# A two-layer transformer stack on one core: the stores of the attention sums move from SyncE's DMA queue to GpSimd's, whose attention program is unrolled, with values staged three pairs ahead

### What is the reference?

```python
# _L0_attn_ref, 16 heads of 8, T = 1024, causal
logits = jnp.einsum('bhqd,bhkd->bhqk', q, k) * scale
logits = jnp.where(causal_mask, neg, logits)
logits = logits - jnp.max(logits, axis=axis, keepdims=True)
e = jnp.exp(logits)
attn = e / jnp.sum(e, axis=axis, keepdims=True)
out = jnp.einsum('bhqk,bhkd->bhqd', attn, v)

# _L1_attn_ref, 16 heads of 8, no mask
score = jnp.einsum('bhqd,bhkd->bhqk', q, k) / np.sqrt(HEAD_DIM).astype(np.float32)
weights = jax.nn.softmax(score, axis=-1)
context = jnp.einsum('bhqk,bhkd->bhqd', weights, v)

# reference
x = x + _layernorm(_L0_attn_ref(_layernorm(x, axis=-1), ...), axis=-1)
x = x + _layernorm(_L0_ffn_ref(_layernorm(x, axis=-1), ...), axis=-1)
x = x + _layernorm(_L1_attn_ref(_layernorm(x, axis=-1), ...), axis=-1)
x = x + _layernorm(_L1_ffn_ref(_layernorm(x, axis=-1), ...), axis=-1)
```

### What was edited?

The function that stores a pair's sums leaves SyncE's program and comes into GpSimd's. GpSimd's loops over pairs are written out. The values of a pair are staged three pairs ahead, behind a store, and no longer four, and the two steps of the denominators shift by one place in the group of four pairs. The signals that tell that a store has landed lose their initial credit.

```diff
--- before.py
+++ after.py
@@ -282,7 +282,7 @@
                 s.exp_done = signal(f"{name}_exp_done", s.n_blocks, 4)
                 s.pv_done = signal(f"{name}_pv_done", TB, 4)
                 s.ctx_evac = signal(f"{name}_ctx_evac", 1, RING)
-                s.ctx_stored = [signal(f"{name}_ctx_stored{u}", 4 * 16, 16) for u in range(2)]
+                s.ctx_stored = [signal(f"{name}_ctx_stored{u}", 4 * 16) for u in range(2)]
                 s.den_in = signal(f"{name}_den_in", 16)
                 s.den_rec = signal(f"{name}_den_rec")
                 s.rec_stored = signal(f"{name}_rec_stored", 16)
@@ -434,22 +434,12 @@
                         .then_inc(pj.loaded.handle, 16)
 
             def attention_dma(sp, at, parts_stored, pj):
-                def store(it, u):
-                    p = it * RING + u
-                    sp.wait_ge(at.ctx_evac.handle, at.ctx_evac.at(p, 1))
-                    for k in range(4):
-                        par, a = k // 2, k % 2
-                        dst = at.ctxT[bass.ds(p * 2 + a, 1)].rearrange("h d (j q i) -> (h d) q j i", q=2, i=P)[:, par]
-                        sp.dma_start(dst, cst[u % 2][32 * k:32 * k + DH + 1, :].rearrange("r (j i) -> r j i", i=P))\
-                            .then_inc(at.ctx_stored[u % 2].handle, 16)
-
                 sp.wait_ge(parts_stored.handle, parts_stored.at(ROUNDS, 0))
                 load_maxima(sp, at, 0, 0, 0)
                 with sp.Fori(0, PAIRS // RING - 1) as it:
                     for u in range(RING):
                         load_maxima(sp, at, it * RING + u + 1, (u + 1) % RING, (u + 1) % 2)
                         load_pair(sp, at, it + 1, u)
-                        store(it, u)
                 for u in range(RING):
                     if u < RING - 1:
                         load_maxima(sp, at, PAIRS - RING + u + 1, u + 1, (u + 1) % 2)
@@ -457,7 +447,6 @@
 
                         sp.wait_ge(at.pv_done.handle, at.pv_done.at(PAIRS - 1, TB - 2))
                         project_load(sp, pj, at, 0)
-                    store(PAIRS // RING - 1, u)
 
             with sp.Fori(0, ROUNDS - 1) as it:
                 for bb in range(RB):
@@ -528,8 +517,8 @@
             def stage_values(pool, at, evac):
 
                 pool.wait_ge(evac.handle, evac.at(ROUNDS, 0))
-                def stage(it, u):
-                    p = it * RING + u
+                def stage(p):
+                    u = p % RING
                     pool.wait_ge(at.ctx_evac.handle, at.ctx_evac.at(p, 1 - RING))
                     pool.tensor_copy(Vop[u][:, :, :, 0:DH].rearrange("k t a d -> k a t d"),
                                      Vs[:, bass.ds(p, 1)].rearrange("k p a t d -> k (p a) t d"))\
@@ -563,25 +552,31 @@
                     pool.wait_ge(at.den_rec.handle, at.den_rec.at(it, 1))
                     pool.dma_start(spread(at.rden[heads(it)]), rec[:]).then_inc(at.rec_stored.handle, 16)
 
-                def group(it, first=False, last=False):
-                    for u in range(RING):
-                        p = it * RING + u
-                        if not (last and u == RING - 1):
-                            split_maxima(p + 1, (u + 1) % 2)
-                        if u == 2 and not first:
-                            reciprocals_out(it - 1)
-                        if not last:
-                            stage(it + 1, u)
-                        if u == 0 and not first:
-                            sums_in(it - 1)
-
-                for u in range(RING):
-                    stage(0, u)
+                def store(p):
+
+                    pool.wait_ge(at.ctx_evac.handle, at.ctx_evac.at(p, 1))
+                    for k in range(4):
+                        par, a = k // 2, k % 2
+                        dst = at.ctxT[p * 2 + a].rearrange("d (j q i) -> d q j i", q=2, i=P)[:, par]
+                        pool.dma_start(dst, cst[p % 2][32 * k:32 * k + DH + 1, :].rearrange("r (j i) -> r j i", i=P))\
+                            .then_inc(at.ctx_stored[p % 2].handle, 16)
+
+                for p in range(RING):
+                    stage(p)
                 split_maxima(0, 0)
-                group(0, first=True)
-                with pool.Fori(1, PAIRS // RING - 1) as it:
-                    group(it)
-                group(PAIRS // RING - 1, last=True)
+                for p in range(PAIRS):
+                    it, u = divmod(p, RING)
+                    if p + 1 < PAIRS:
+                        split_maxima(p + 1, (p + 1) % 2)
+                    if p:
+                        store(p - 1)
+                        if p + RING - 1 < PAIRS:
+                            stage(p + RING - 1)
+                    if it and u == 1:
+                        sums_in(it - 1)
+                    if it and u == 3:
+                        reciprocals_out(it - 1)
+                store(PAIRS - 1)
                 sums_in(PAIRS // RING - 1)
                 reciprocals_out(PAIRS // RING - 1)
 
```

### What did one profiled run look like?

How to read it: one execution, slowest core, us unless ns; L and a number is a source line. 1 busy time by engine, 2 the same in 40 slices (tenths; PEclk the granted TensorE clock), 3 DMA queues, 4 the chain that set the end, 5 groups by cost and what they waited for, 6 DMA issues and landing times.

```text
span 1847.0 us, 39625 instructions
## 1 busy us (share of the span) xinstructions
PE 1513.5 (82%) x14376; PEld 626.1 (34%) x14376; DVE 1337.2 (72%) x1884; ACT 1164.6 (63%) x2355; POOL 170.2 (9%) x416
## 2 busy tenths in 40 slices
PE   3489999999987499648965699999999999966655
PEld 2244444444443344333432122222222222223423
DVE  3757777777772534564466799999999999626766
ACT  4337777777776222332222399999999999944343
POOL 4300100000010000020002000000000000000000
PEclk9669999999999589867986599999999999987878
DMA  4421111111111200041003111111111111030000
GB/s 101 139 65 36 36 37 34 35 35 36 34 34 47 55 1 1 1 67 36 0 0 52 18 29 27 29 28 29 27 30 26 30 27 30 10 84 13 23 0 23
DMA packets 104490, 62.95 MB, mean 34 GB/s; under 512 B 69600, under 2 KB 85168, under 8 KB 104336
## 3 DMA queue, kind: packets, MB, share of 16 engines
q1 hardware_dynamic: 100976, 57.46, 12.9%
q0 software_dynamic: 1616, 1.89, 0.4%
q10 hardware_dynamic: 1744, 1.45, 0.4%
HBM read 40.03 MB, written 19.92 MB: 32 GB/s over the span
## 4 chain that ended last, share of the span: by engine, by line
PE 56%; ACT 20%; DVE 13%; issue 7%; DMA 1%; ACTq 0%; SPq 0%; DVEq 0%; POOL 0%; POOLq 0%
PE bank L1156 17%; ACT Pr L677 16%; PE bank L1134 12%; PE bank L1285 4%; PE wide L1271 3%; PE bank L1271 3%; PE wide L1102 3%; DVE negm L901 3%; DVE st L818 2%; ACT cst L685 2%; DVE qk L884 2%; PE wide L1049 2%; PE bank L1083 1%; PE wide L1083 1%; DVE yl L836 1%
## 5 line engine op out<-in xcount | busy, mean ns | idle before, releaser
L901 DVE TENSOR_REDUCE negm<-wide 128x1 f32<-128x1024 f32 (+3 forms) x896 | 945.4, 1103 | 143.6 <-PE wide L1083 117.7
L677 ACT ACTIVATE Pr<-bank 128x512 f32<-128x512 f32 (+3 forms) x1792 | 893.7, 553 | 143.3 <-PE bank L1083 78.1
L1156 PE MATMUL bank<-Pr,Vop 128*32 128x256 f32 (+1 forms) x6912 | 550.7, 379 | 26.0 <-ACT cst L685 25.1
L1102 PE MATMUL wide<-Kop,Qop 48*128 48x512 bf16 (+3 forms) x1792 | 533.2, 377 | 46.8 <-DVE negm L901 39.5
L1134 PE MATMUL bank<-Qop,Kop 51*128 51x512 bf16 (+3 forms) x1984 | 544.9, 344 | 30.2 <-issue 25.0
L1134 PEld LDWEIGHTS bank<-Qop,Kop 51*128 51x128 bf16 x1984 | 139.4, 94 | 356.9 <-ACT Pr L677 261.5
L1156 PEld LDWEIGHTS bank<-Pr,Vop 128*32 128x32 f32 x6912 | 142.7, 108 | 273.3 <-issue 122.9
L1102 PEld LDWEIGHTS wide<-Kop,Qop 48*128 48x128 bf16 x1792 | 116.9, 94 | 90.5 <-DVE negm L901 66.3
L1049 PE MATMUL wide<-ident,xn 128*128 128x128 f32 x128 | 30.8, 427 | 107.0 <-DVE xn L836 107.0
L1083 PE MATMUL wide<-masks,identb 64*128 64x128 bf16 (+1 forms) x512 | 103.4, 211 | 0.0
L1083 PE MATMUL bank<-masks,identb 64*128 64x128 bf16 (+1 forms) x512 | 102.8, 206 | 0.0
(11 more groups left out here) (212 smaller groups left out, 1608.8 us busy)
## 6 DMA issues: line engine op xcount, KB each, us to landing
ctxT<-cst SPq DMA_DIRECT2D x256, 18.0 KB
scr_0q<-parts SPq DMA_DIRECT2D x4, 768.0 KB, 4.0
scr_0k<-parts SPq DMA_DIRECT2D x4, 768.0 KB, 5.3
Qop<-scr_0q SPq DMA_DIRECT2D x64, 48.0 KB
Kop<-scr_0k SPq DMA_DIRECT2D x64, 48.0 KB
scr_1q<-parts SPq DMA_DIRECT2D x64, 48.0 KB, 2.3
scr_1k<-parts SPq DMA_DIRECT2D x64, 48.0 KB, 2.3
Qop<-scr_1q SPq DMA_DIRECT2D x64, 48.0 KB
```

Of the source, the lines that this page charges most:

```text
L677: act.activation(by_head(Pr[kt % 4])[:, a, c:c + n], at.bank[e][:, 0:n], ACT.Exp)\
L901: dve.tensor_reduce(negm[u % 2][:, heads[0]:heads[-1] + 1, qt], src, AX.X, ALU.max, negate=True)\
L1102: last = pe.matmul(w[:, 0:m], Qop[u][rows, tok(qt)], Kop[u][rows, c:c + m], start=True, stop=not diag)
L1156: last = pe.matmul(pv[32 * k:32 * k + 32, lo * P:hi * P], Vop[u][:, kt, a, :], by_head(Pr[kt % 4])[:, a, c:c + (hi - lo) * P], start=kt == ...
```

### How fast was the old version?

| | |
|---|---|
| time, median of 3 runs | 1852.49 us |
| profiled execution | 1848.58 us, span 1847.0 us |
| TensorE matmul busy | 1513.5 us (82%) |
| VectorE busy | 1337.2 us (72%) |
| ScalarE busy | 1164.6 us (63%) |
| GpSimd busy | 170.2 us (9%) |
| stretch 125 to 560 us (causal attention) | TensorE 399.19, VectorE 333.59, ScalarE 325.58 us busy of 435.00; granted clock 0.98 |
| stretch 1040 to 1605 us (second attention) | TensorE 551.84, VectorE 551.68, ScalarE 541.40 us busy of 565.00; granted clock 0.99 |

### Did it help?

New time over old: 0.9894, so faster.

The changed kernel took 1828.02 us (median of 10 runs, 1822.63 to 1831.66), the kernel before 1849.88 us in the 10 runs taken beside them (1838.9 to 1862.49). The ratio is 0.9894, 95% interval 0.9868 to 0.992: about 1.1% faster. The profiled execution took 1823.87 us, its span is 1822.0 us.

What follows compares the result with a forecast made beforehand. The prediction took TensorE's causal-attention waits for maxima rows, held behind SyncE's four stores, as the limit the change removes. GpSimd's added work was off the path: 1852.5 - 19 = 1833 us, range 1817 to 1856.

Steps and rivals of the forecast that it cites:

- The wait before the first scores is the wait for the maxima rows: Causal attention: TensorE's 18.2 us in 25 waits before score matmuls, with no releaser named, read as waiting for maxima rows.
- Without the stores in front, the rows land some 3 us ahead of need: Causal pair boundary: the rows' loads go out near 453.8 and land some 3 us early, even if loads stretch 1 or 2.
- About 18, perhaps 20 us over all boundaries: Causal attention: removing the waits before the scores saves about 18 us, perhaps 20 over all 31 boundaries.
- The stores stand between the copied maxima and their rows, and that is what costs: SyncE at a causal boundary: four stores (4.07 us) are queued before the two row loads; the change takes them out.
- GpSimd pays 3 to 5 us per pair, off the path: GpSimd: four stores should cost 3 to 5 us per pair, on an engine idling 11 to 13 us of each.
- The earlier split of the maxima and the staging three pairs ahead earn nothing: GpSimd: the split already ended by 450.51 against a transpose at 453.15, and values staged three pairs ahead are still early.
- A partial gain is likelier than slower: the exponentials at the boundary may take half back: Causal boundary: softmax exponentials take back half, 1843 us; likelier than the slower case, about 1875 (slower by over 1%: 0.09).

### Why was the prediction right, and which of its steps were not?

**The main cause.** The kernel is faster because SyncE, which issues the DMAs of the attention one after another, had almost as much to issue per causal pair as the pair lasts, and TensorE could begin the next pair only when the last of it, the rows of the maxima, had landed. In the kernel before SyncE spent 7.9 us on twelve loads of the next operands (the short gaps between them counted in), 4.1 us on the four stores of the sums and 1.6 us on the two loads of the maxima rows, 13.9 us from the first load to the last row, where TensorE needs 13.93 us for a pair without such waits. One pair in the kernel before shows it (start us, us, instruction [idle before, releaser]):

```profile
459.94 0.32 SPq L402 DMA_DIRECT2D Qop<-scr_0q  x1
...
467.54 0.28 SPq L404 DMA_DIRECT2D Kop<-scr_0k  x1
468.10 4.05 SPq L443 DMA_DIRECT2D ctxT<-cst  x4
472.20 1.60 SPq L413 DMA_DIRECT2D Qop<-mst  x2
...
475.10 0.37 PE L1134 MATMUL bank<-Qop,Kop 51*128 51x512 bf16 x1 [0.30 <-issue]
```

SyncE itself could go on to the next loads only when TensorE was through with the scores of a pair, so that each held up the other. SyncE's own waits for this, between 200 and 540 us, in the kernel before and then in the changed one, show how little room it had and how much it got:

```profile
SPq L402 <- PE bank L1083: 12.2, 12, 3.2
...
SPq L402 <- PE bank L1078: 92.3, 23, 4.2
```

In the changed kernel SyncE needs 9.5 us from a pair's first load to its last row (427.11 to 436.57) and waits some 4 us of each pair.

Taking the 4.1 us of stores out of that queue cut a causal pair from 14.66 to 14.80 us (two profiles) to 13.93 (two profiles), 21 to 25 us over 29 pairs, against 21.9 us between the medians of the two kernels. With the stores alone put back into SyncE's queue the kernel took 1847.5 us, 0.999 of the time before. With four further stores added to it the time rose to 1.0474 of before, the causal pair to 17.89 us, and SyncE waited for nothing in the same stretch.

**The step: The wait before the first scores is the wait for the maxima rows.** Right. The profile named no releaser for it. It showed 18.2 us in 25 such waits; they vanished with the change, came back when the stores alone were put back (16.7 us in 25), and grew to 73.7 us in 28 with four stores more. The start of the scores follows the rows by a fixed time: it comes 1.30 us after SyncE has finished issuing them in the pair above (473.80 and 475.10), and just as long after in the pairs looked at with the rows moved ahead of the stores (447.57 and 448.87) and with four more stores (458.88 and 460.18).

**The step: Without the stores in front, the rows land some 3 us ahead of need.** Right. In the changed kernel their issue ended at 436.57 and the next pair's scores began at 441.07, 4.5 us later, so 3.2 us more than the 1.30 above.

**The step: About 18, perhaps 20 us over all boundaries.** Near as a total, but it is made up otherwise. The 29 pairs won 21 to 25. TensorE's idle time in them fell by 16.5 us (36.1 and 36.3 us in the two profiles before, 19.7 in both of the changed kernel), as 18.2 us of waits went and some shorter ones came. The other 5 to 10 us are the granted clock: it stood at 0.98 and 0.99 over these pairs before, and at 1.00 in the changed kernel, and the same matmuls were busy for 394.1 and 388.7 us before against 384.3 and 384.2. In the first profile two pairs carried most of it, taking 16.3 and 16.4 us with hardly any idle time:

```profile
373.50:389.80 16.30, 16.07 (x212) 8.02 (x209) 11.79 (x14) 11.18 (x27) 1.75 (x6) 0.81 0.12 30
492.70:509.10 16.40, 16.18 (x211) 8.03 (x209) 11.79 (x14) 11.17 (x27) 1.75 (x6) 0.80 0.12 30
```

In a second profile of the kernel before no pair was longer than 15.3 us, so these two belong to one execution. The forecast had no term for the clock. With four more stores per pair on SyncE, where TensorE's idle time grew to 77.7 us, the clock of the 29 pairs was 0.85 and the matmuls were busy for 441.1 us. So in these runs the clock was lower where TensorE waited most; that the waits are its cause is not shown.

**The step: The stores stand between the copied maxima and their rows, and that is what costs.** Right as a place, incomplete as a cause. When the rows' loads were moved ahead of the stores, with all still on SyncE, the pairs fell only to 14.33 us, 9.5 to 13.8 us in all, and 10.0 us of waits remained: the queue still went round in 14.17 us, and now the loads of the next operands held the rows back. The length of the queue counts, not only its order. The forecast had read the 4.07 us in front of the rows, and had not summed the queue: SyncE's issues fill the pair of the kernel before almost from end to end, which was to be seen ahead.

**The step: GpSimd pays 3 to 5 us per pair, off the path.** Off the path it is: the pairs are steady, and the second attention took 570.9 us with either queue. The size was too high: 2.18 us for four stores. The Trainium skill, "DMA: Bandwidth & Descriptors", section "Issuing engine by pattern", says that DMAs from SyncE and ScalarE are generally faster than GpSimd's. For the issue of these stores (9 rows in 4 pieces of 512 bytes) the traces show the reverse, 0.83 us each on SyncE and 0.56 on GpSimd. The same page, section "Issuing engines are not separate DMA queues", says that spreading DMAs over several issuing engines saves only the time of the sequencer that initiates them, "which is usually small relative to the DMA itself". The first half is just what is seen here, as that time was the whole gain. For one DMA the trace agrees with the second half too: such a store landed 2.0 us (median) after GpSimd had issued it in 0.56. But SyncE had eighteen DMAs to issue per pair, one after another, and their issues together filled it.

**The step: The earlier split of the maxima and the staging three pairs ahead earn nothing.** Right: with these parts of the change and the stores on SyncE the ratio was 0.999, interval 0.9962 to 1.0018.

**The step: A partial gain is likelier than slower: the exponentials at the boundary may take half back.** Seen, but small: 5.1 us of new waits for ScalarE's exponentials in 30 boundaries, and 14.8 us in 29 in place of 13.3 in 26 for its copy of the sums, 6 to 7 us against the 18.2 that went.

**What no step spoke of.** The last two causal pairs, where TensorE makes no more scores for the maxima and VectorE has none to take, ran at a granted clock of 0.56 in both profiles of the changed kernel and took 38.6 us; in the first profile of the kernel before they ran at 1.00 and took 25.75, in the second at 0.56 and 38.85. Against the first profile 12.9 us of the gain are thus given back. In turn the stage between the attentions took 465.6 us in both profiles of the changed kernel, against 472.6 and 474.9 of the kernel before, with the same VectorE work (266.9 us in each) and a mean clock of 0.80 against 0.78. That is not a gift of the stores on GpSimd: the kernel with four more stores on SyncE had 466.3 us there, also at 0.80. Both are the clock in stretches whose work the change leaves nearly as it is. Between the first profiles of the two kernels they nearly cancel (12.9 us lost, 9.2 won), and the spans differ by 25.0 us. Between the second ones nothing is lost at the end and 7.1 us are won behind it, and the spans differ by 31.7. What sets the clock's course in a given execution was not settled by these runs. That the forecast of 1833 us met 1828 so closely is in part luck.

### What carries over to other kernels?

Sum what each issuing engine has to issue per iteration, with the short gaps between the issues, and compare it with the iteration (here 13.9 us in a pair of 14.7): such a queue can set the pace even if no engine looks like it, and its sign here was a wait that the profile left without a releaser. Reordering it bought a part, 9.5 to 13.8 us; moving four issues of a pair to an idle engine bought it whole, 21 to 25 us. And look at the clock of each stage before a difference of a few microseconds between two profiles is put down to a change.

### What did the runs show of the hardware that was not expected?

- What a store costs SyncE to issue went down by more than half when its pieces were halved: 0.83 us (median) for 36 pieces of 512 bytes, 0.28 for 18. Four whole stores took 4.07 us with the gaps between them, eight halves 3.60. Pieces are not all of it, nor are bytes: in one pair a load of 48 KB into `Qop` was issued in 0.32 us and one of 32 KB in 0.70. What sets these costs is not shown.
- GpSimd issued the same stores in 0.56 us each, against 0.83 on SyncE, and VectorE's busy time did not change by it (1337.2 us before and after).
- TensorE's granted clock fell to about half while TensorE was still 94% busy, in the two pairs where the score matmuls for the maxima are over (0.56 in the changed kernel, 36.93 us busy of 39.20). Ahead of it TensorE had been 95% busy at 1.00. From 545 to 557 us the trace has it busy without a break at 0.50, the lower of its two levels, 1.2 of 2.4 GHz. In four of the eight profiles the same pairs ran at 1.00 throughout.
